# Moving the token copy to VectorE and reordering TensorE's work inside each attention slot

### What does this kernel compute?

```python
def ffn(x, Wr, br, W1, b1, W2, b2):            # 8 experts, 128 -> 512 -> 128
    xt = x.reshape(-1, 128)
    probs = softmax(xt @ Wr + br)
    gate, idx = max(probs, -1), argmax(probs, -1)
    h1 = maximum(einsum('th,ehf->etf', xt, W1) + b1[:, None, :], 0.0)
    ye = einsum('etf,efh->eth', h1, W2) + b2[:, None, :]
    return einsum('te,eth->th', one_hot(idx, 8), ye) * gate[:, None]

def attn(x, Wq, Wk, Wv, Wo):                   # 16 heads of 64
    q, k, v = (heads(x @ W) for W in (Wq, Wk, Wv))
    q, k = rope(q, cos, sin), rope(k, cos, sin)
    a = softmax(einsum('bhqd,bhkd->bhqk', q, k) / 8)
    return merge(einsum('bhqk,bhkd->bhqd', a, v)) @ Wo

x = x + 0.5 * ffn(layernorm(x), ...)
x = x + attn(layernorm(x), ...)
x = x + 0.5 * ffn(layernorm(x), ...)
```

### Which lines change?

In both expert stages the copy of the turned tokens to `XT` goes from ScalarE to VectorE, ahead of VectorE's ReLU; in the last stage it stands together with the step that takes the token numbers. A wait of VectorE for `xt_out` is dropped, since VectorE now writes `XT` itself. In attention, TensorE's order inside a slot changes from

- V slots: scores, V, head 0, output projection, q/k, head 1
- other slots: scores, head 0, q/k, output projection, head 1

to

- V slots: scores, head 0, V, head 1, q/k, output projection
- other slots: scores, head 0, q/k, head 1, output projection

where "head 0" and "head 1" are the transposes of the exponentials. ScalarE now copies head 0's bank before V's. The core of the diff:

```diff
-            def copy_x(j, p):
-                act.wait_ge(s.xt_mm, j + 1)
-                if not (isinstance(j, int) and j < 2):
-                    act.wait_ge(s.h_mm, j - 1)
-                act.activation(XT[:, p, :], bank[X_BANK[p]][:, 0:P], ACT.Copy).then_inc(s.xt_out, 1)
...
-            def take_token(j, r):
-
+            def copy_x(j, r):
                 dve.wait_ge(s.xt_mm, j + 1)
-                dve.tensor_tensor(token[:, j:j + 1], XG[:, r % RING, D:D + 1],
-                                  con[:, C_TOKEN + TILES + j:C_TOKEN + TILES + j + 1], ALU.min).then_inc(s.token_set, 1)
+                if not (isinstance(j, int) and j < 2):
+                    dve.wait_ge(s.h_mm, j - 1)
+                dve.tensor_copy(XT[:, r % 2, :], bank[X_BANK[r % 2]][:, 0:P]).then_inc(s.xt_out, 1)
+                if n == 1:
+                    dve.tensor_tensor(token[:, bass.ds(j, 1)], XG[:, r % RING, D:D + 1],
+                                      con[:, bass.ds(C_TOKEN + TILES + j, 1)], ALU.min).then_inc(s.token_set, 1)
...
+            if not (first and g < 1):
+                pe_turn_e(pe, *shifted(b, g, -1), 0)
             v = v_slot(g)
-            if v:
-                if not (last and v[0] == 0):
-                    if early(b, g - 1):
-                        pe.wait_ge(ffn[1].rank_out, 1)
-                    pe.wait_ge(rope_w, G + LEAD) if ahead(b, g - 1, last) else None
-                    pe_project_v(pe, v[0], v[1], P_BANK)
-                pe_turn_e(pe, *shifted(b, g, -1), 0)
-                if not (first and g < 4):
-                    pe_wo(pe, *shifted(b, g, -4))
-                if ahead(b, g, last):
-                    pe.wait_ge(v_set, 4 * b + g + 1 if g < PAIRS else 4 * b + g - 1)
-                    pe_project_qk(pe, *shifted(b, g, LEAD))
+            if v and not (last and v[0] == 0):
+                if early(b, g - 1):
+                    pe.wait_ge(ffn[1].rank_out, 1)
+                pe.wait_ge(rope_w, G + LEAD) if ahead(b, g - 1, last) else None
+                pe_project_v(pe, v[0], v[1], P_BANK)
+            if not (first and g < 1) and v:
                 pe_turn_e(pe, *shifted(b, g, -1), 1)
-            else:
-                if not (first and g < 1):
-                    pe_turn_e(pe, *shifted(b, g, -1), 0)
-                if ahead(b, g, last):
-                    pe.wait_ge(rope_w, G + LEAD)
-                    pe_project_qk(pe, *shifted(b, g, LEAD))
-                if not (first and g < 4):
-                    pe_wo(pe, *shifted(b, g, -4))
-                if not (first and g < 1):
-                    pe_turn_e(pe, *shifted(b, g, -1), 1)
+            if v and ahead(b, g, last):
+                pe.wait_ge(v_set, 4 * b + g + 1 if g < PAIRS else 4 * b + g - 1)
+            elif ahead(b, g, last):
+                pe.wait_ge(rope_w, G + LEAD)
+            if ahead(b, g, last):
+                pe_project_qk(pe, *shifted(b, g, LEAD))
+            if not (first and g < 1) and not v:
+                pe_turn_e(pe, *shifted(b, g, -1), 1)
+            if not (first and g < 4):
+                pe_wo(pe, *shifted(b, g, -4))
...
+            if not (first and g < 1):
+                act_et(act, *shifted(b, g, -1), 0)
             v = v_slot(g)
             if v and not (last and v[0] == 0):
                 act_v(act, 4 * b + g if g < PAIRS else 4 * b + g - 2, v[0], v[1], P_BANK)
-            if not (first and g < 1):
-                act_et(act, *shifted(b, g, -1), 0)
```

More of the change, by code:

```diff
@@ L507, in slot @@
                     copy_w1(q + (r + 2) // RING, (r + 2) % RING)
-                    copy_x(q * RING + r + 2, r % 2)
                 if r % 2 == 1:
@@ L518, in ffn_scalar @@
                 load_expert(0, r)
-            for r in range(2):
-                copy_w1(0, r)
-                copy_x(r, r)
+            copy_w1(0, 0)
+            copy_w1(0, 1)
             for r in range(RING):
@@ L770, in route_late @@
             if j == 12:
-                dve.wait_ge(s.xt_out, 15)
                 wide = len(tiles_of(1, 1)) * EXPERTS
@@ L827, in multiply @@
             load_expert(0, 0)
-            if n == 1:
-                for j in range(2):
-                    take_token(j, j)
+            for j in range(2):
+                copy_x(j, j)
             for j in range(RING):
-                if n == 1:
-                    take_token(j + 2, j + 2)
+                copy_x(j + 2, j + 2)
                 relu(0, j)
@@ L842, in tile @@
             def tile(q, r, ahead=True, more=True):
-                if more and n == 1:
-                    take_token(q * RING + r + 2, r + 2)
+                if more:
+                    copy_x(q * RING + r + 2, r + 2)
                 relu(q, r, ahead)
```

### Where does the old version spend its time?

How to read it: one execution, slowest core, us unless ns; L and a number is a source line. 1 busy time by engine, 2 the same in 40 slices (tenths; PEclk the granted TensorE clock), 3 DMA queues, 4 the chain that set the end, 5 groups by cost and what they waited for, 6 DMA issues and landing times.

```text
span 934.6 us, 22970 instructions
## 1 busy us (share of the span) xinstructions
PE 860.9 (92%) x6369; PEld 675.7 (72%) x6370; DVE 672.6 (72%) x1731; ACT 611.5 (65%) x1919; POOL 360.7 (39%) x406
## 2 busy tenths in 40 slices
PE   3759998899999999999999999999999999989994
PEld 3659997676666766677777777677676676679994
DVE  5564465668878788687777867777688889758555
ACT  1236664666676767777777677776778677766672
POOL 0547400773332323333232333332333267514763
PEclk9669998999999999999999999999999999999998
DMA  9923321344312121222212212122221122212326
GB/s 292 294 66 97 95 77 45 93 117 108 96 46 55 45 54 48 56 52 50 56 45 57 52 49 57 48 54 51 56 52 48 47 77 69 69 30 67 90 85 199
DMA packets 79708, 73.44 MB, mean 79 GB/s; under 512 B 13824, under 2 KB 57888, under 8 KB 79648
## 3 DMA queue, kind: packets, MB, share of 16 engines
q1 hardware_dynamic: 75040, 63.30, 25.8%
q0 software_dynamic: 4608, 9.46, 3.3%
HBM read 20.24 MB, written 18.92 MB: 42 GB/s over the span
## 4 chain that ended last, share of the span: by engine, by line
PE 78%; DVE 9%; issue 4%; ACT 2%; POOL 2%; DMA 2%; SPq 1%; DVEq 1%; ACTq 0%; POOLq 0%
PE bank L1000 12%; PE bank L1027 12%; PE bank L1009 11%; PE bank L983 9%; PE bank L362 8%; PE bank L378 7%; PE bank L989 6%; PE bank L1035 5%; PE bank L1017 3%; PE bank L436 1%; DVE negmax L1236 1%; ACT w_raw L1142 1%; POOL XN L935 1%; PE bank L339 1%; DVE X L737 1%
## 5 line engine op out<-in xcount | busy, mean ns | idle before, releaser
L1398 POOL TENSOR_TENSOR qk<-qk,w_raw 128x512 f32<-128x512 f32 x128 | 163.4, 1276 | 430.3 <-DMA w_raw<-rot_w 426.0
L1149 ACT ACTIVATE E<-bank,negmax 128x256 f32<-128x256 f32 x512 | 237.1, 474 | 9.0 <-DVE negmax L1236 8.6
L1236 DVE TENSOR_REDUCE negmax<-bank 128x2 f32<-128x512 f32 x256 | 164.1, 682 | 44.0 <-PE bank L1000 43.0
L1009 PE MATMUL bank<-con,E 128*128 128x128 f32 x1024 | 157.3, 276 | 1.4 <-ACT ET L1142 0.7
L1009 PEld LDWEIGHTS bank<-con,E 128*128 128x128 f32 x1024 | 119.6, 140 | 40.0 <-issue 25.2
L1000 PE MATMUL bank<-qk 64*128 64x256 f32 x1024 | 145.3, 402 | 2.1 <-POOL qk L1398 2.1
L1229 DVE TENSOR_TENSOR qk<-bank,con 128x512 f32<-128x512 f32 x128 | 87.8, 686 | 58.3 <-PE bank L983 58.3
L1000 PEld LDWEIGHTS bank<-qk 64*128 64x128 f32 x1024 | 88.2, 186 | 56.5 <-issue 38.2
L362 PE MATMUL bank<-XT,W_tile 128*128 128x128 f32 x768 | 104.9, 281 | 3.0 <-ACT XT L484 2.2
L1149 ACT ACTIVATION_READ_ACCUMULATOR E<-bank,negmax 128x1 f32 x512 | 106.8, 209 | 0.0
L1142 ACT ACTIVATE ET<-bank 128x512 f32<-128x512 f32 x128 | 76.5, 598 | 42.3 <-PE bank L1009 37.8
(11 more groups left out here) (124 smaller groups left out, 1473.0 us busy)
## 6 DMA issues: line engine op xcount, KB each, us to landing
w_raw<-rot_w SPq DMA_DIRECT2D x512, 64.0 KB
grouped_x<-blank SPq DMA_DIRECT2D x12, 258.0 KB, 3.6
XG<-grouped_x SPq DMA_DIRECT2D x48, 64.5 KB
XG<-grouped_x SPq DMA_DIRECT2D x48, 64.0 KB, 2.0
grouped_y<-Y SPq DMA_DIRECT2D x48, 64.0 KB
X<-in_x SPq DMA_DIRECT2D x4, 512.0 KB, 7.2
W<-in_w SPq DMA_DIRECT2D x1, 2048.0 KB, 14.8
XN<-results SPq DMA_DIRECT2D x8, 256.0 KB, 3.5
```

Source lines behind the costliest of these rows:

```text
L1009: mm = pe.transpose(bank[T_BANK][:, kt * SEQ + t * P:kt * SEQ + (t + 1) * P], E[:, g % 2, x, t, kt * P:(kt + 1) * P], ident)
L1149: ins = act.activation(E[:, p, x, t, :], bank[2 * p + x][:, t * SEQ:(t + 1) * SEQ], ACT.Exp, bias=negmax[:, p, x, t:t + 1], accum_out=tota ...
L1236: dve.tensor_reduce(negmax[:, p, x, :], bank[2 * p + x][:, :].rearrange("p (t s) -> p t s", t=QT), AX.X, ALU.max, negate=True).then_inc(ma ...
L1398: pool.tensor_tensor(pair, pair, w_raw[:, g % 2, :], ALU.add).then_inc(qk_set, 1)
```

### What were the times without the change?

| | before |
|---|---|
| time, median of 3 runs | 936.4 us |
| profiled execution: time / span | 936.41 us / 934.6 us |
| TensorE busy | 860.9 us (92%) |
| TensorE weight loads | 675.7 us (72%) |
| VectorE busy | 672.6 us (72%) |
| ScalarE busy | 611.5 us (65%) |
| GpSimd busy | 360.7 us (39%) |
| TensorE's share of the chain that ended last | 78% |

### What did the forecast say?

The prediction took TensorE to bound the kernel in both stages touched, with two short latencies deciding in attention. It summed 936.4 + 27 + 6 - 0 + 1, rounded down a little to 968 us; range 954 to 977 us.

### What happened to the run time?

The kernel now needs 3.3% more time.

| | before | after |
|---|---|---|
| time, median | 936.4 us | 967.32 us (966.81 to 968.0, 4 runs) |
| ratio | | 1.0332, 95% interval 1.0314 to 1.035 |
| span of the profiled execution | 934.6 us | 965.1 us |
| attention: first scores to those of the last slot | 163.56 to 813.10: 649.5 us | 164.85 to 842.58: 677.7 us |

The kernel is slower by 30.9 us. The mean granted TensorE clock is 0.973 in both profiled executions, so the clock doesn't account for it. Of the 30.5 us between the two spans, 28.2 lie in attention, 1.3 ahead of it and 1.0 behind it (965.1 - 842.58 against 934.6 - 813.10).

A forecast was written before the change was run, and what follows sets the result against it.

The forecast's parts named there:

- A V slot grows by 0.43 us: Attention, 62 V slots: the output projection (0.43 us) now comes behind the wait for V's copy, 27 us in all.
- V to q/k is a fixed latency: Attention, V slots: V projection to q/k projection takes 1.65 us whatever work stands between.
- In the other slots TensorE waits for the copy of head 0: Attention, 48 slots without V or slot 4: TensorE waits 0.13 us before the second transposes, 6 us in all.
- the time from the end of ScalarE's copy to the next transposes: Attention, slots without V: about 0.05 us to wake TensorE after the 1.29 us the copy needs.
- Slot 4 stays as it is: Attention, slot 4 of each batch: it waits for the second copy behind the same exponentials in any case, 0 us.
- the way to a faster kernel: Attention: waits are mostly TensorE queue slack, and the output projection hides slot 4's copy; near 931 us, chance of faster 0.06.
- The token copy on VectorE costs 1 us: Last expert stage: a fuller VectorE during the routing costs 1 us; nothing else counted for the copy.
- the argument for the steady part: First expert stage, steady part: TensorE is busy 40.00 of 40 us, so moving the copy off ScalarE gains nothing.
- slots that wait elsewhere already: Attention: some of the slots counted as growing already wait elsewhere, so the sum was rounded down a little to 968 us.

### Why was the prediction right?

It said 968 us, and the kernel took 967.32. The main cause is the one it named: the output projection was taken out of the two intervals in which TensorE waits for ScalarE to empty a bank. With it alone put back between the two heads' transposes, and everything else as changed, the kernel took 941.77 us instead of 967.32, so 25.5 of the 30.9 us hang on where that one block stands. Three terms of the sum were off in size and one step was wrong, and their errors cancelled.

- *A V slot grows by 0.43 us, 62 of them cost 27 us.* Right in kind, a little large: they grew from 5.29 to 5.67 us, 22.3 us in all. The step that V to q/k is a fixed latency held to 0.02 us (1.65 before, 1.63 after). Before, head 0's transposes and the output projection filled it, and head 1's transposes (0.43 us) stood outside; after, head 1's alone stand in it, and head 0's (0.41) and the output projection (0.43) stand outside. That is 0.41 us more outside; less those 0.02 and 0.01 in the q/k projection it makes the 0.38 us. The prediction counted the output projection's 0.43 us and took the rest as equal. 62 times 0.38 would be 23.6 us; three V slots didn't grow, two of the first batch, which have no output projection yet, and one of batch 14. With the V slots put back alone, the kernel took 944.99 us, 22.3 us less than after the change.
- *In the other slots TensorE waits for the copy of head 0, 48 times 0.13 us, 6 us.* Right in kind, too small: most of these slots grew by about 0.25 us, 8.8 us in all. The mis-sized term is the time from the end of ScalarE's copy to the next transposes. It was taken as 0.05 us, read from the wait of the q/k projection for V; here the copy ended at 449.07 and the transposes began at 449.21, 0.14 us. Head 0 to head 1 was 1.43 us instead of the 1.34 forecast. The last 0.03 us is a wider step from head 1 to the output projection, 0.47 us, against 0.44 us from those transposes to the next block before. 48 times 0.25 would be 12 us; five of these slots, which had waited for other things (5.0 to 6.1 us long before), became shorter instead.
- *Slot 4 stays as it is, since it waits for the second copy behind the same exponentials.* Wrong. Before, the copy waited for head 1's transposes (it began 0.64 us behind their start) and not for the exponentials, which left 0.20 us of room. The new order starts these transposes 0.21 us earlier and puts the output projection under the wait for the copy, so the copy now begins directly behind the exponentials. Slot 4 fell from 5.82 to 5.63 us, -2.9 us in all. The prediction had named this, the output projection hiding the copy that slot 4 waits for, as part of the way to a faster kernel; it is real, and 16 slots of it are too few.
- *The token copy on VectorE costs 1 us, in the last stage.* Too small, and one place was missed. With that copy moved alone, the kernel was 3.3 us slower (939.25 against 935.93). TensorE starts the first expert stage 1.26 us later, since VectorE is still summing the router's weights when the first tokens are ready. From there to the start of attention nothing more was lost (104.1 us before, 104.0 after), so the argument for the steady part held. The last stage took 1.8 us longer with the copy moved alone, and 1.0 us longer in the kernel after, so the 1 us of the prediction was about right there; what sets it isn't shown.
- *Costs add.* With the new order of attention alone the kernel took 965.06 us (+29.1), with the token copy alone 939.25 (+3.3); the sum, 32.4, is 1.5 us over the 30.9 of both together. Of that 0.5 us may be the difference between two sets of runs, as the kernel before took 935.93 us beside these and 936.4 beside the kernel after.

The prediction's terms were +27, +6, 0 and +1, which make 970.4 us; it took 2.4 off for slots that wait elsewhere already, without working that out; by the two terms above such slots took about 4.5 off. The traces show +22.3, +8.8, -2.9 and +2.3 (1.3 ahead of attention, 1.0 behind it). The mechanism of the main term is right; that the total came within 1 us is partly luck.

### What carries over to other kernels?

When one buffer is written, emptied by another engine and written again, measure the round trip in the trace and count the work that stands inside it. A reordering that only pushes an independent block out of that interval costs about the block's whole length if the interval was just full (0.38 us a slot for a block of 0.43 us here), and nothing else in the kernel has to change for that. The Trainium skill, "Perfetto Trace Analysis", section "Optimizing Tensor Performance", advises to rotate independent matmul groups through several PSUM banks, so that one is emptied under the next; here both heads' transposes share one bank, which is what makes the 1.43 us a floor. Whether a second bank would lift it wasn't tried.

Before moving work to the engine with the lower busy share, look at what that engine does at the moment when the work first becomes ready: a free average didn't help the first tokens, which stood behind a 1.22 us reduction.

### What did the runs show of the hardware?

- TensorE's answer to a copy by ScalarE took 0.04 to 0.05 us from the end of the copy to the weight load of the q/k projection (454.49 to 454.54) and to that of slot 4's transposes of the output (433.02 to 433.06, 444.84 to 444.89), but 0.11 to 0.12 us to that of head 1's transposes (449.07 to 449.18, 453.79 to 453.91), into the same bank as slot 4's. The runs don't tell why.
- A wait of TensorE for a copy can stand in the profile as "issue". After the change 92.1 us stand so before the weight loads of the transposes, and 46 us of the idle time there lie in front of head 1's, which start 0.11 to 0.12 us behind the end of ScalarE's copy in the slots shown. Most of the rest, 42 us, lies behind the scores, 0.33 us in each slot.
- TensorE's busy time grew by 29.9 us without one matmul more, so most of a short stall is not seen in busy time, only in the distance between starts. In the V slot after, the last V matmul starts at 453.46 and head 1's transposes at 453.94; before, head 0's transposes started 0.23 us behind that matmul (405.88 to 406.11). The stall is then 0.25 us, and only 0.09 us of it lie outside the rows' durations (453.46 + 0.39 to 453.94).
